# Expert routing inside an attention stage: choices by maximum and equality, one operation per unit, the rest behind the stage, and scores issued ahead of value products and turns

**Profiler page.** How to read it: one execution, slowest core, us unless ns; L and a number is a source line. 1 busy time by engine, 2 the same in 40 slices (tenths; PEclk the granted TensorE clock), 3 DMA queues, 4 the chain that set the end, 5 groups by cost and what they waited for, 6 DMA issues and landing times. The chain is left out here.

```text
span 1348.9 us, 32532 instructions
## 1 busy us (share of the span) xinstructions
PE 1275.6 (95%) x12093; PEld 822.8 (61%) x12111; DVE 871.8 (65%) x2851; ACT 766.2 (57%) x3896; POOL 107.3 (8%) x162
## 2 busy tenths in 40 slices
PE   5798989999999999999999999999999997999898
PEld 3575658888788887888866666533322332233766
DVE  5896895555555554555544442599999979992224
ACT  3101215555555555555555555459998876988542
POOL 0361000000000000000000000050000001210040
PEclk9898989999999999999999999999999989999999
DMA  2001120001000000000000000110000001010621
GB/s 56 0 1 36 36 62 26 19 25 54 14 20 25 25 23 10 25 25 19 8 2 2 2 2 2 51 30 15 5 2 1 1 1 54 19 53 2 178 63 48
DMA packets 33695, 35.24 MB, mean 26 GB/s; under 512 B 5497, under 2 KB 28353, under 8 KB 33537
## 3 DMA queue, kind: packets, MB, share of 16 engines
q1 hardware_dynamic: 31680, 30.28, 7.7%
q0 software_dynamic: 1024, 2.10, 0.5%
q10 hardware_dynamic: 832, 0.79, 0.2%
HBM read 27.26 MB, written 5.11 MB: 24 GB/s over the span
## 5 line engine op out<-in xcount | busy, mean ns | idle before, releaser
L798 PE MATMUL banks<-c_fill,c_A 128*128 128x320 f16 (+1 forms) x1760 | 422.5, 282 | 0.0
L1008 DVE TENSOR_TENSOR c_h<-c_hall,c_h 128x2 f16<-128x2 f32 x1024 | 164.1, 160 | 321.5 <-ACT c_hall L773 321.5
L771 ACT ACTIVATE c_h<-banks 128x2 f16<-128x2 f32 x1024 | 176.4, 172 | 278.4 <-PE banks L845 274.0
L1855 DVE TENSOR_REDUCE d_mx<-banks 128x2 f32<-128x1024 f32 x256 | 298.5, 1216 | 15.9 <-PE banks L1643 13.2
L1437 ACT ACTIVATE d_ex<-banks 128x512 f32<-128x512 f32 x512 | 271.6, 603 | 36.4 <-PE banks L1670 31.8
L848 PE MATMUL banks<-c_h,c_A 128*128 128x2 f16 x1024 | 181.7, 177 | 0.0
L813 PE MATMUL banks<-xT,wt 128*128 128x128 f32 x768 | 179.1, 315 | 0.0
L840 PE MATMUL banks<-c_h,c_A 128*128 128x2 f16 x1024 | 178.6, 174 | 0.0
L773 ACT ACTIVATE c_hall<-banks 128x2 f32<-128x2 f32 x1024 | 177.2, 173 | 0.0
L1683 PE MATMUL banks<-d_ex,d_vs 128*32 128x256 f32 x2048 | 166.0, 397 | 9.3 <-ACT d_ot L1468 9.2
L775 ACT ACTIVATE c_hq<-banks 128x2 f16<-128x2 f32 x1023 | 171.2, 167 | 0.0
(11 more groups left out here) (299 smaller groups left out, 1686.8 us busy)
## 6 DMA issues: line engine op xcount, KB each, us to landing
wt<-in_moe SPq DMA_DIRECT2D x64, 192.0 KB, 2.4
r_wr<-in_moe SPq DMA_DIRECT2D x23, 256.0 KB, 2.9
e_wt<-in_moe SPq DMA_DIRECT2D x8, 256.0 KB, 2.6
d_rows<-d_part SPq DMA_DIRECT2D x96, 8.0 KB
moe_in<-ident SPq DMA_DIRECT2D x1, 1472.0 KB, 6.8
r_xb<-moe_in SPq DMA_DIRECT2D x5, 256.0 KB, 4.0
moe_out<-r_yb SPq DMA_DIRECT2D x5, 256.0 KB, 3.4
x<-in_x SPq DMA_DIRECT2D x4, 256.0 KB, 4.3
```

The costliest lines, as they stand in the source:

```text
L771: nc.scalar.activation(h1[:, s, :], guess(s), ACT.Gelu, scale=1.0 / ZSCALE).then_inc(h1_done, 1)
L798: nc.tensor.matmul(ps[6 - 2 * (s // HALF)][:, P:P + n], A12[:, 0, :], fill[:, 0:n], start=False, stop=True, skip_group_check=True)
L1855: nc.vector.tensor_reduce(mx[:, g % 2, kh, tile, 2 * heads:2 * heads + 2], banks[:, pair(use):pair(use) + 2, :], AX, ALU.max).then_inc(pai ...
```

**Old kernel.**

- time, median of three: 1351.73 us
- profiled execution: 1350.67 us, span 1348.9 us
- TensorE busy: 1275.6 us (95%)
- VectorE busy: 871.8 us (65%)
- ScalarE busy: 766.2 us (57%)
- first and last maximum of the attention start at: 883.9 us, 1216.9 us
- 950 to 1000 us: TensorE 47.2, VectorE 48.0, ScalarE 45.2 us busy of 50
- 1200 to 1250 us: TensorE 47.0, VectorE 22.5, ScalarE 42.9 us busy of 50

**Computes.**

```python
scores = jnp.einsum('bhsk,bhtk->bhst', Q[..., :KPH], K) / math.sqrt(KPH)
attn = jax.nn.softmax(scores, axis=-1)
ao = jnp.einsum('bhst,bhtv->bhsv', attn, V)
...
mla_out = ao @ o_w + o_b
probs = jax.nn.softmax(mla_out @ router_w + router_b, axis=-1)
topw, topi = jax.lax.top_k(probs, TOPK)                     # TOPK = 2, E = 8
topw = topw / (topw.sum(-1, keepdims=True) + 1e-08)
combine = jnp.sum(jax.nn.one_hot(topi, E) * topw[..., None], axis=-2)
h1 = gelu(jnp.einsum('bsd,edf->ebsf', mla_out, w1) + b1[:, None, None, :])
h2 = jnp.einsum('ebsf,efd->ebsd', h1, w2) + b2[:, None, None, :]
return hs + 0.3 * jnp.einsum('bse,ebsd->bsd', combine, h2)
```

**Modification.** The choice of two experts per token no longer compares every pair of probabilities: it takes the maximum of the logits, marks its place by equality (ties broken by a descending number), takes that one out, and repeats. One such operation goes behind the maximum of each of 12 units, one that adds the choices up, and nine of placing behind those of others. The softmax, the expert and biases of each block and the weights come behind the last maximum, at units 256, 258 and 268. TensorE issues the scores of a unit ahead of the first value product of a half and ahead of the turn of a finished half. The program of the transfer queue is as it was.

```diff
 LOGIT_AT = 168
-EXP_AT = 171
-PLACE_AT = 182
+EXP_AT = 262
+PLACE_AT = 184
+PICKS, PLACES = 12, 10
+PICK_AT = {t: k for k, t in enumerate((168, 169, 171, 172, 173, 174, 175, 176, 177, 178, 180, 181))}
+HIT_AT = 182
+PLACED_AT = {t: k for k, t in enumerate((184, 185, 187, 188, 189, 190, 191, 192, 193))}
...
-    elif k < 14:
-        link(compare(nc, pr, beats, E1, range(k - 6, k - 5)))
-    elif k == 14:
-        link(count(nc, rk, beats, E1))
...
+    elif k == 6:
+        link(nc.vector.scalar_tensor_tensor(out=rest, in0=e["pick"][:, 0], scalar=-3e38, in1=pr, op0=ALU.mult, op1=ALU.add))
+    elif k == 7:
+        link(nc.vector.tensor_reduce(best, rest, AX, ALU.max))
+    else:
+        second = k > 7
+        pick = e["pick"][:, 1 if second else 0]
+        part = k - 8 if second else k - 2
+        if part == 0:
+            link(nc.vector.tensor_tensor(pick, rest if second else pr, over(best if second else tot), ALU.is_equal))
+        elif part == 1:
+            link(nc.vector.tensor_tensor(pick, pick, desc.rearrange("p (o e) -> p o e", o=1).broadcast_to([P, TB, E1]), ALU.mult))
+        elif part == 2:
+            link(nc.vector.tensor_reduce(best, pick, AX, ALU.max))
+        else:
+            link(nc.vector.tensor_tensor(pick, pick, over(best), ALU.is_equal))
...
+def values_late(unit):
+    return [(k, piece) for k, piece in values_at(unit) if k % TB == 0 and piece == 0]
...
@@ TensorE, iteration t
                 if t in BLOCKS_AT:
                     turn_blocks(BLOCKS_AT[t])
-                if turn_at(t) is not None:
-                    turn_outputs(turn_at(t))
-                elif t < ALL_UNITS:
+                if t < ALL_UNITS:
                     scores(t)
+                for k, piece in values_late(unit - 1):
+                    values(k, piece)
...
                 if 0 <= unit < ALL_UNITS:
                     weights(unit)
-                if turn_at(t) is not None and t < ALL_UNITS:
-                    scores(t)
+                if turn_at(t) is not None:
+                    turn_outputs(turn_at(t))
                 for k, piece in values_at(unit):
-                    values(k, piece)
+                    if (k, piece) not in values_late(unit):
+                        values(k, piece)
...
+            def block_experts():
+                step(nc.vector.tensor_tensor(square, first(nb[:], E1), upto, ALU.mult))
+                step(nc.vector.tensor_reduce(en[:], square, AX, ALU.add))
+                step(nc.vector.tensor_tensor(every, first(en[:], BLOCKS), last(number, E1), ALU.is_le))
+                step(nc.vector.tensor_reduce(of[:], every, AX, ALU.add))
+                step(nc.vector.tensor_scalar(of[:], of[:], float(E1 - 1), None, ALU.min))
+                nc.vector.tensor_copy(of_i[:], of[:]).then_inc(of_done, 1)
...
@@ VectorE, iteration t
-                if turn_at(t) is not None:
-                    outputs(turn_at(t))
                 if t in BLOCKS_AT:
                     blocks_turned(BLOCKS_AT[t])
...
                 if t < ALL_UNITS:
                     maximum(t)
+                if turn_at(t) is not None:
+                    outputs(turn_at(t))
                 if t and t % UNITS == 0 and t <= ALL_UNITS:
                     top_of(t // UNITS - 1)
+                if t in PICK_AT and t != LOGIT_AT:
+                    pick_step(nc, step, PICK_AT[t], e, 0, desc)
+                if t == HIT_AT:
+                    hits()
+                if t in PLACED_AT and t != PLACE_AT:
+                    place_step(PLACED_AT[t])
+                if t == ALL_UNITS:
+                    block_experts()
+                if t == ALL_UNITS + 2:
+                    weight_step(nc, step, 0, e, 0, route)
+                    block_biases()
+                if t == EXP_AT + 6:
+                    for k in range(1, 11):
+                        weight_step(nc, step, k, e, 0, route)
+                    both_weights()
```

More of the change, by code:

```diff
@@ L1045, in attention_experts @@
         "ld_c": sem("e_ld_c"), "ld_w": [sem("e_ld_w0"), sem("e_ld_w1")],
-        "pr": sb("e_pr", [P, NT, E1]), "tot": sb("e_tot", [P, TB]), "beats": sb("e_beats", [P, TB, E1 * E1]),
+        "pr": sb("e_pr", [P, NT, E1]), "tot": sb("e_tot", [P, TB]), "best": sb("e_best", [P, TB]),
         "rk": sb("e_rk", [P, TB, E1]), "pick": sb("e_pick", [P, TOPK, TB, E1]), "w12": sb("e_w12", [P, TOPK, TB]),
@@ L1060 @@
 WRING = 6
[L1061 to L1064, removed]
 AOT_AT = {156: 0, 158: 1}
@@ L1068, with pick_step @@
 LOGIT_AT = 168
-EXP_AT = 171
-PLACE_AT = 182
+EXP_AT = 262
[4 more added lines that the diff above has]
+PLACED_AT = {t: k for k, t in enumerate((184, 185, 187, 188, 189, 190, 191, 192, 193))}
 BLOCKS_AT = {257: 0, 260: 1, 263: 2, 268: 3, 271: 4, 274: 5}
 SENT_BEHIND = {11: range(0, 6), 12: range(6, 12), 13: range(12, TOPK * TB)}
[L1075 to L1090, removed]
+def pick_step(nc, link, k, e, b, desc, logits=None, free=None, use=0):
     tiles = slice(TB * b, TB * b + TB)
-    pr, tot, beats, rk, pick = e["pr"][:, tiles], e["tot"][:], e["beats"][:], e["rk"][:], e["pick"][:]
-    flat = lambda t: t.rearrange("p i e -> p (i e)")
-    wide = tot.rearrange("p (i o) -> p i o", o=1).broadcast_to([P, TB, E1])
+    pr, tot, best, rest = e["pr"][:, tiles], e["tot"][:], e["best"][:], e["rk"][:]
+    over = lambda t: t.rearrange("p (i o) -> p i o", o=1).broadcast_to([P, TB, E1])
     if k == 0:
@@ L1101, in route_step @@
             ins.then_inc(free, 1)
-            link.eng.wait_ge(free, done["logits"])
+            link.eng.wait_ge(free, use + 1)
         else:
@@ L1106, in route_step, with weight_step @@
         link(nc.vector.tensor_reduce(tot, pr, AX, ALU.max))
[L1107 to L1115, removed]
-    elif k < 14:
-        link(compare(nc, pr, beats, E1, range(k - 6, k - 5)))
-    elif k == 14:
-        link(count(nc, rk, beats, E1))
[L1120 to L1126, removed]
+    elif k == 6:
[14 more added lines that the diff above has]
+            link(nc.vector.tensor_tensor(pick, pick, over(best), ALU.is_equal))
+def weight_step(nc, link, k, e, b, done):
     tiles = slice(TB * b, TB * b + TB)
@@ L1132, in weight_step @@
     if k == 0:
+        nc.vector.tensor_tensor(pr, pr, wide, ALU.subtract).then_inc(done["arg"], 1)
+    elif k == 1:
+        link(nc.vector.tensor_tensor(rk, e["pick"][:, 0], e["pick"][:, 1], ALU.add))
+        link.eng.wait_ge(done["ex"], b + 1)
+    elif k == 2:
+        link(nc.vector.tensor_reduce(tot, pr, AX, ALU.add))
+    elif k in (3, 8):
+        link(nc.vector.reciprocal(tot, tot))
+    elif k in (4, 10):
+        link(nc.vector.tensor_tensor(pr, pr, wide, ALU.mult))
+    elif k == 5:
         link(nc.vector.tensor_tensor(pr, pr, rk, ALU.mult))
-    elif k == 1:
+    elif k == 6:
         link(nc.vector.tensor_reduce(tot, pr, AX, ALU.add))
-    elif k == 2:
+    elif k == 7:
         link(nc.vector.tensor_scalar(tot, tot, 1e-8, None, ALU.add))
-    elif k == 3:
-        link(nc.vector.reciprocal(tot, tot))
-    elif k == 4:
+    elif k == 9:
         link(nc.vector.tensor_scalar(tot, tot, 0.3, None, ALU.mult))
-    elif k == 5:
-        link(nc.vector.tensor_tensor(pr, pr, wide, ALU.mult))
 PARTS = 3
@@ L1208, in pair_uses @@
     for t in range(T_END + 3):
-        if turn_at(t) is not None:
-            turns[turn_at(t)] = n
-            n += 1
         if t == LOGIT_AT:
@@ L1222, in pair_uses @@
             units[t] = n
+            n += 1
+        if turn_at(t) is not None:
+            turns[turn_at(t)] = n
             n += 1
@@ L1311, in attention @@
     LOGIT_PS, PLACE_PS = counted(LOGIT), counted(PLACE)
-    STEPS_BIAS = 33
     pr, tot, rk, pick, at_i, w12, b1 = (e[k] for k in ("pr", "tot", "rk", "pick", "at", "w12", "b1"))
@@ L1315, in attention @@
     tri = sb("r_tri", [P, 2, P], BF16)
-    con = sb("r_con", [P, E1 + E1 * E1 + BLOCKS + E1])
+    con = sb("r_con", [P, 3 * E1 + 2 * E1 * E1 + BLOCKS])
+    st = sb("r_st", [P, E1])
     hit = sb("r_hit", [P, TB + 1, E1], BF16)
@@ L1335, in attention @@
     hit_done, of_done, tokens_out, mla_out, rdve = (sem("r_" + n) for n in ("hit", "of", "tokens", "mla", "dve"))
-    route = {"arg": sem("r_arg"), "ex": sem("r_ex"), "logits": LOGIT + 1}
+    route = {"arg": sem("r_arg"), "ex": sem("r_ex")}
+    bias_done = sem("r_bias")
     logit_ps, up_ps, hb_done, down_ps, yb_done = (sem("r_" + n) for n in ("logit", "up", "hb", "down", "yb"))
@@ L1492, in _ @@
             nc.scalar.preload_act_table(ACT.Gelu)
-            act.wait_ge(rdve, STEPS_BIAS)
+            act.wait_ge(bias_done, 1)
             for j in range(BLOCKS):
@@ L1876, in _ @@
             step = Chain(ve, rdve)
[L1878 to L1894, removed]
@@ L1896, in place_step @@
-            def place_step(k):
[L1897 to L1910, removed]
+            above, name, desc = (con[:, E1 * k:E1 * k + E1] for k in range(3))
@@ new lines, in _, with last @@
```

(89 more changed lines are left out.)

**Forecast.** VectorE was taken to set the pace from the first score unit to the last maximum. From 1351.7 us, -14 for the stage, +16.5 for TensorE's wait and +1 for the tail gave about 1355 us, range 1346 to 1362.

**After the run.** Run time stayed within half a per cent, up by 0.49%.

The changed kernel took 1357.19 us, the median of 20 runs (1348.22 to 1359.82), against 1350.67 us of the kernel before in 20 runs (1343.34 to 1355.93): ratio 1.0049, 95% interval 1.0032 to 1.0066. It is a little slower. The profiled execution took 1358.54 us, its span 1356.6 us.

A forecast was written before the change was run, and what follows sets the result against it.

The forecast's parts named there:

- The length of that wait: TensorE at the first turn of blocks, behind the last maximum: late experts and queued loads make it wait some 16.5 us.
- The attention gets shorter by 14 us: Attention stage up to the last maximum: ends some 14 us sooner, from less routing work and less VectorE idle time.
- fewer routing operations: VectorE in the attention: routing falls from about 13.5 us to 22 short operations of 5.5 us, saving 8 us.
- the new order of scores, value products and turns: Attention: scores issued ahead of first value product and turn take perhaps 6 of VectorE's 15.9 us of idle time.
- The tail costs 1 us more: Tail: twelve choice operations instead of three precede the second exponential; perhaps 1 us shows, an estimate.
- the two outcomes to which the prediction gave 0.6 and 0.3: Whole kernel's time: within 0.5% of the kernel before, chance 0.6; slower, chance 0.3.
- The way to the other side: Whole kernel: nearly all stage idle time goes, loads overlap better, 20 us gain against 14 us stall, 1346 us; faster 0.1.

**Why the prediction held in its range, and where its terms were off.**

The main cause of the slower time is a wait of TensorE that the change made: the experts of the blocks are now worked out only behind the last maximum, the transfer queue's program stands at them ahead of six weight loads and of the loads of the gathered blocks, and TensorE needs those blocks right behind the last maximum, with all later work of the stage behind them in its program. It sat idle 16.8 us. With only the block loads moved ahead of the queue's wait for the experts, the changed kernel took 1337.4 us, 0.9891 of the kernel before; with only the experts worked out inside the attention again it took 1341.1 us; and the kernel before with nothing changed but that the experts and biases of the blocks come behind the last maximum went up to 1367.1 us. So the rest of the change was worth some 13 us, and this one wait and what followed it cost some 20.

- **The length of that wait.** Forecast 16.5 us, from the six operations, the first issue, 6.0 and 3.2 us of issue and 4.5 us of landing; the trace has 16.8. The parts were 1.8, 1.0, 5.9, 4.1 and 4.1 us: the issue of the block loads took 0.9 us longer than before the change and the landing 0.4 us less than forecast, the rest came as forecast. It could be told beforehand because the program of the queue was unchanged and only the order in it counted. The Trainium skill, "DMA: Bandwidth & Descriptors", section "Anatomy of one DMA — SWDGE (gpsimd) path", says that the engines which move data never wait on semaphores, the sequencer that issues does, ahead of dispatch. The traces of these loads, issued by SyncE, agree: with the block loads ahead of the queue's wait for the experts they went out at 1176 us, so the scattered tokens were there by then; in the changed kernel they went out at 1215.75 us, behind the last of the weights'.
- **The attention gets shorter by 14 us.** It was 12.2 between the two profiles: from the first maximum to the last top VectorE was busy 8.1 us less (307.2 instead of 315.3) and idle 4.1 us less (14.8 instead of 18.9). The forecast had 8 us from fewer routing operations and 6 us of idle time from the new order of scores, value products and turns. With the old order put back alone, its profile gives the routing 6.0 us, 6.9 of busy time less 1.0 more idle, so this term was too large. It gives the order 6.3 us, but only 3.4 of them, ahead of routing, are sure; the other 2.9 lie where the clocks of the two profiles differ, and the medians of the two kernels are 3.9 us apart. So the 6 us of the forecast are neither shown nor refuted. The forecast also took the stretch behind the logits as paced by VectorE alone. TensorE ran there at half clock in part, and VectorE waited up to 1.3 us for a score product between the new short operations. How much of it is at half clock differs from run to run: granted 0.96 the changed kernel took 114.4 us for it, and granted 1.00, with the same program up to there and VectorE busy as long (108.8 and 108.9 us), 111.5.
- **What comes behind the wait.** The prediction let the work go on at the old pace, with nothing in its sum for the clock, and that is the step that was missing. TensorE came back from 16.8 us of idle at half clock: four turns took 1.12 instead of 0.66 us, the value products behind them 1.08 instead of 0.64 until 1229 us, and the stretch took 30.1 instead of 28.0 us. With 72 products whose result is thrown away put into the wait it took 28.0 again. The Trainium skill, "TensorE: Matmul & The Clock Gate", "Part 1: The HAM clock gate", has a clock of two levels, half after idleness and full when busy; the granted clock of 0.55 in the wait and 0.91 behind it, against 1.00 with the products, agrees.
- **The tail costs 1 us more.** The prediction had twelve choice operations instead of three ahead of the second batch's exponential, with 1 us of them to show. The tail, from the last reciprocal on, came out 0.3 us shorter in the two profiles. The mechanism was there: ScalarE waited 0.98 us for the longer chain of choices before the second exponential. But TensorE, waiting in turn, went on at half clock for 3.45 us in the profile before and at full clock in the one after, which hid it: the same five groups of products from there on took 3.9 us before and 2.4 after. At a granted clock of 0.98 over the tail, the old choice took 101.3 us from the last reciprocal to the end (the kernel before with late experts and biases) and the new one 101.8 to 102.7 (the changed kernel and its four variants), which agrees with an extra cost of 0.5 to 1.5 us, though on one profile of the old choice; the kernel before was granted 0.96 and took 103.0. ScalarE's and TensorE's timelines, before and then after:

```profile
1263.94 0.26 ACT L1454 ACTIVATE e_pr<-e_pr 128x64 f32<-128x64 f32 x1
...
1266.19 1.22 PE L1761 MATMUL banks<-r_wr,r_hb 128*128 128x128 f32 x4 [2.35 <-ACT r_hb L1461]
1267.21 1.06 PE L1752 MATMUL banks<-r_xbT,r_wr 128*128 128x128 f32 x4
```

```profile
1272.97 0.26 ACT L1450 ACTIVATE e_pr<-e_pr 128x64 f32<-128x64 f32 x1 [0.98 <-DVE e_pr L1116]
...
1275.21 0.71 PE L1757 MATMUL banks<-r_wr,r_hb 128*128 128x128 f32 x4 [3.31 <-ACT r_hb L1457]
1275.76 0.61 PE L1748 MATMUL banks<-r_xbT,r_wr 128*128 128x128 f32 x4
```

Sum: forecast -14 + 16.5 + 1 = +3.5 us; the two traces have -12.2 + 17.1 + 2.1 - 0.3 = +6.7 us behind the first maximum, and the medians of the two kernels' 20 runs differ by 6.5 us. So the loss was forecast at about half its size. Three of the misses add to it, 1.8 us in the attention, 0.6 in the wait and 2.1 for the clock behind it; the tail's 1.3 us the other way are luck of the clock in good part. That the time forecast, 1355 us, still lies only 2 us under the measured 1357.2 has a second piece of luck in it: it was added up from 1351.7 us, the median of three runs, which is 1.1 us above that of 20. And the interval of the ratio, 1.0032 to 1.0066, holds the line of 0.5% that parts the two outcomes to which the prediction gave 0.6 and 0.3, so the runs don't decide between them. The way to the other side that the prediction named, 20 us of gain against 14 of wait, didn't happen. Nothing of the wait was hidden: with the block loads ahead of the queue's wait the kernel took 1357.2 - 1337.4 = 19.8 us less, where the wait and the clock behind it add up to 17.1 + 2.1 = 19.2.

**What to carry to other kernels.**

When a result is made later because its own consumer has time, look at everything that stands behind the wait for it in the consumer's program: here, with TensorE's wait gone, the weights were issued from 1209 us and first used at 1232 us, so they could be late, but the blocks' loads behind them in the same in-order queue could not wait at all. Issue transfers in the order in which their data are needed, not in the order in which they were once ready. And price a long new wait of TensorE with the half-clock stretch behind it, here 2.1 us on 16.8 and, in the kernel before with late experts and biases, 3.1 us on 16.6.

**What the runs showed of the hardware that was not expected.**

- The same program gets a different clock in different runs. The changed kernel, the one with the block loads ahead of the wait and the one with products in the wait have the same instructions on all compute engines up to the last top, and from 1092 to 1108 us TensorE was granted 0.68, 0.79 and 1.00. Short pauses of TensorE don't tell it either: a pause of 2.35 us in the tail was followed by half clock in the kernel before, one of 3.31 us by full clock in the kernel after. So a difference of 1 to 3 us between two profiles in such places means little by itself.
- A load whose source is chosen by a number read from on-chip memory takes about 1 us of the issuing program (six in 5.93 us, though each issue itself is only 0.34 us of it). A plain block load takes 0.5 to 0.8 us (six in 3.15 to 4.62 us), in the median 0.51 to 0.54 of it the issue itself. The six took 3.15 to 3.73 us where they went out by themselves, and 4.04 to 4.62 us right behind the six weight loads, the last of whose data were still on their way.
